# Linear attention as one stretch of 32 chunks, and a spiking layer with three groups under way

**Profile.** One profiled execution on the slowest core, in us unless ns is written; L12 is line 12 of the kernel. 1 busy time (PEld: TensorE's weight loads), 2 busy tenths in 40 slices (PEclk: granted clock), 3 DMA queues, 4 the chain that ended last, 5 costly groups with the idle time before them and its releaser, 6 DMA issues. The chain is left out here.

```text
span 10916.7 us, 121217 instructions
## 1 busy us (share of the span) xinstructions
PE 8477.2 (78%) x42366; PEld 4632.5 (42%) x42478; DVE 5884.0 (54%) x11351; ACT 4352.7 (40%) x7535; POOL 2290.3 (21%) x2066
## 2 busy tenths in 40 slices
PE   4877585976989889889887788788787799656565
PEld 1222253642333356456543444444344344344444
DVE  6777331025677466346436678655443656555554
ACT  3666231112555555235325466442111344333332
POOL 1100112021111011001002244230000010276766
PEclk8888676977999899999987898788777899888887
DMA  3221231112221000000000000000000333365656
GB/s 64 45 46 27 50 78 61 62 54 41 40 40 32 13 13 2 9 13 2 9 0 13 1 1 1 1 10 0 5 0 6 58 52 50 88 193 176 191 178 187
DMA packets 243489, 521.61 MB, mean 48 GB/s; under 512 B 55051, under 2 KB 94837, under 8 KB 241431
## 3 DMA queue, kind: packets, MB, share of 16 engines
q1 hardware_dynamic: 154887, 232.49, 10.7%
q0 software_dynamic: 88064, 282.15, 8.7%
HBM read 425.31 MB, written 75.53 MB: 46 GB/s over the span
## 5 line engine op out<-in xcount | busy, mean ns | idle before, releaser
L818 ACT ACTIVATE probs<-scores 128x1024 f32<-128x1024 f32 (+4 forms) x960 | 868.4, 937 | 887.4 <-PE scores L695 629.1
L907 DVE TENSOR_REDUCE row_max<-ring 128x1 f32<-128x512 f32 (+3 forms) x1792 | 1025.2, 626 | 248.9 <-PE ring L669 223.1
L695 PE MATMUL scores<-query_stack,key_stack 99*128 99x512 bf16 (+3 forms) x2816 | 851.3, 394 | 164.6 <-DVE levels L929 77.5
L3347 POOL DMA_INDIRECT r_got<-in_L_ffn_tables,r_pick_now x832 | 817.8, 983 | 328.1 <-issue 245.2
L3472 PE MATMUL r_psum_y<-r_diagonal,r_got 128*128 128x128 f32 x4096 | 578.0, 310 | 374.8 <-ACT r_diagonal L3529 374.8
L715 PE MATMUL outputs<-probs,head_values 128*32 128x512 f32 (+3 forms) x5632 | 783.7, 631 | 101.8 <-ACT probs L815 98.9
L3472 PEld LDWEIGHTS r_psum_y<-r_diagonal,r_got 128*128 128x128 f32 x4096 | 561.5, 224 | 436.3 <-ACT r_diagonal L3529 430.7
L815 ACT ACTIVATE probs<-levels,quant 128x1024 f32<-128x1024 uint8 x512 | 612.7, 1234 | 333.2 <-DVE levels L929 329.9
L929 DVE TENSOR_SCALAR levels<-scores 128x1024 uint8<-128x1024 f32 x512 | 607.5, 1219 | 181.8 <-PE scores L695 150.0
L669 PE MATMUL ring<-key_stack,query_stack 96*128 96x512 bf16 (+3 forms) x1792 | 609.6, 383 | 62.1 <-DMA key_stack<-normed_parts 40.0
L3281 DVE TENSOR_TENSOR_SCAN state<-decay,added 128x1024 f32<-128x1024 f32 x256 | 571.0, 2270 | 32.4 <-ACT decay L3239 32.4
(11 more groups left out here) (617 smaller groups left out, 15714.8 us busy)
## 6 DMA issues: line engine op xcount, KB each, us to landing
joined_heads<-heads_out SPq DMA_DIRECT2D x512, 32.0 KB, 2.0
expert_w<-in_L_ffn_w SPq DMA_DIRECT2D x16, 1024.0 KB, 11.0
r_got<-in_L_ffn_tables,r_pick_now POOLq DMA_INDIRECT x832, 3.7
quant_parts<-parts SPq DMA_DIRECT2D x48, 256.0 KB, 5.3
query_stack<-quant_parts SPq DMA_DIRECT2D x48, 256.0 KB, 8.7
key_stack<-quant_parts SPq DMA_DIRECT2D x48, 256.0 KB, 8.0
query_stack<-cross_parts SPq DMA_DIRECT2D x48, 256.0 KB, 8.8
normed_parts<-parts SPq DMA_DIRECT2D x48, 256.0 KB, 5.0
```

What stands on the lines that cost most here:

```text
L695: last = nc.tensor.matmul(out[:, off:GROUP], keys, q_stack[0:rows, h, half * GROUP + off:(half + 1) * GROUP], start=True, stop=not edge)
L818: nc.scalar.activation(dst, s_ps[0:k_rows, 2 * (e % 2):2 * (e % 2) + 2, off:GROUP], ACT.Exp, scale=scale).then_inc(probs_ready, 1)
L907: nc.vector.reduce_max(row_max[:, i, qt, at:at + 1], src[:, 0:cols], AX.X).then_inc(ring_read, 1)
L3347: nc.gpsimd.indirect_dma_start(out=b["got"][:, n, :], out_offset=None, in_=b["tables"], in_offset=bass.IndirectOffsetOnAxis(ap=b[picks][:, ...
```

**Starting point.**

| what | value |
|---|---|
| time, median of 3 runs | 10916.18 us (10889.77 to 10919.7) |
| profiled execution, its own time | 10918.54 us |
| its span | 10916.7 us |
| granted TensorE clock, mean | 0.846 |
| TensorE busy | 8477.2 us (78%) |
| VectorE busy | 5884.0 us (54%) |
| ScalarE busy | 4352.7 us (40%) |

**Reference program.**

```python
def _L2_ffn_ref(x, W_fc, W_proj):                 # spiking
    h = jnp.square(jax.nn.relu(jnp.einsum('bsd,fd->bsf', x, W_fc)))     # f = 1024
    y = jnp.einsum('bsf,df->bsd', h, W_proj)
    def step(mem, _):
        reset = spike_fn(mem - 1.0)                # (u > 0)
        mem_new = 0.9 * mem + y - reset * 1.0
        return (mem_new, spike_fn(mem_new - 1.0))
    _, spks = jax.lax.scan(step, jnp.zeros_like(y), None, length=5)
    return jnp.sum(spks, axis=0) / 5

def _L3_attn_ref(x, ...):                          # linear attention, 16 heads of 16, 4 kv heads
    q, k, v = x @ Wq + bq, (x @ Wk + bk) @ Wc @ We, (x @ Wv + bv) @ Wc @ We
    ...                                            # heads, k and v repeated
    qf, kf = elu(q) + 1.0, elu(k) + 1.0
    kv_cum = jnp.cumsum(jnp.einsum('bhsf,bhsd->bhsfd', kf, v), axis=2)
    num = jnp.einsum('bhsf,bhsfd->bhsd', qf, kv_cum)
    den = jnp.einsum('bhsf,bhsf->bhs', qf, jnp.cumsum(kf, axis=2))[..., None] + 1e-6
    y = x + (num / den) @ Wo + bo                  # heads back together
    return (y - mean(y)) / jnp.sqrt(var(y) + 1e-5) * gamma + beta

x = _layernorm(x + _L2_ffn_ref(x, ...))
x = _layernorm(x + _L3_attn_ref(x, ...))
```

**Modification.** The spiking layer gets one function, `spiking_step`, with one block for three groups: the products of group g, the spikes of group g - 1, and the norm of group g - 2. Of the norm, the mean stands after the third hidden product, the variance after the seventh, and the spreading of the root after the fourth drive step. Hidden products get four PSUM banks for two, the norm two for four; the drive's loop is turned round (hidden slices outside), and the division by the number of steps goes into the norm's sum.

Linear attention becomes one block for all four batches. `linear_order` lists all steps; each engine walks this list and does its own. A chunk has five places between its parts, where the next batch's features and the last batch's closing stand. Features, rows of keys and values have two buffers, products two banks for three, outputs one for two, and all else (`sums`, `spread`, features, projection, norm) shares a ring of four banks in the order of the list. Spreading is a transpose for a product with the identity. The first norm's mean goes into the weights by `centre_products`, ahead of the block.

```diff
-        with nc.Fori(0, BATCH) as b:
-            linear_features(chip, b, wq, bq, wkv, bkv, wc, wk, wkv_up, q_f, k_f, k_rows, v_rows)
-            linear_chunks(chip, q_f, k_f, k_rows, v_rows, ot)
-            with banks(nc, "norm_psum", [P, 8, GROUP], F32) as norm_ps:
-                add_norm(chip, [bass.ds(b * SEQ + j * GROUP, GROUP) for j in range(HALVES)], norm_ps, bias=bo,
-                         product=(wo, lambda j, r: ot[:, r, j * GROUP:(j + 1) * GROUP]), affine=(affine[:, 0, :], affine[:, 1, :]))
+        centre_products(chip, [wo], [bo])
+        linear_stretch(chip, {...}, q_f, k_f, k_rows, v_rows, ot)
+
+RING = 4
+
+def linear_order():
+    plan = {}
+    def put(place, *steps):
+        plan.setdefault(place, []).extend(steps)
+    slot = 5
+    for m in range(BATCH):
+        at = slot * TILES * (m - 1)
+        for j in range(HALVES):
+            put(at + 2 * j, ("down", m, j))
+            put(at + 5 + 2 * j, ("latent", m, j))
+        for i in range(FEATURES):
+            start = at + 10 + 5 * (i // 2) + 3 * (i % 2)
+            put(start, ("job", m, i))
+            put(start + 1, ("low", m, i))
+            put(start + 2, ("feature", m, i))
+            if i in (2, 3):
+                put(start + 2, ("value_rows", m, i - 2))
+    for b in range(BATCH):
+        for j in range(HALVES):
+            at = slot * (TILES * b + 4 * j + 7)
+            for c in range(FC):
+                put(at + 1 + 2 * c, ("y", b, j, c))
+                put(at + 2 + 2 * c, ("y_sum", b, j, c))
+            for r in range(2):
+                if r:
+                    put(at + 6 + 13 * r, ("mean", b, j, r))
+                put(at + 7 + 13 * r, ("centre", b, j, r))
+                put(at + 10 + 13 * r, ("var", b, j, r))
+                put(at + 11 + 13 * r, ("recip", b, j, r))
+                put(at + 13 + 13 * r, ("rstd", b, j, r))
+                put(at + 15 + 13 * r, ("scale", b, j, r))
+    order, chunks = [], TILES * BATCH
+    for n in range(min(plan) // slot, max(plan) // slot + 1):
+        live = lambda k, step_: [step_] if 0 <= k < chunks else []
+        extra = [plan.get(slot * n + p, []) for p in range(slot)]
+        order += live(n, ("products", n, 0)) + live(n, ("products", n, 1)) + extra[0] + live(n, ("mask", n, 0)) + live(n, ("products", n, 2))
+        order += live(n, ("mask", n, 1)) + live(n, ("products", n, 3)) + live(n, ("add_state", n)) + live(n, ("mask", n, 2)) + extra[1] + live(n, ("mask", n, 3))
+        order += live(n - 1, ("outputs", n - 1)) + live(n, ("state", n)) + live(n - 1, ("raw", n - 1)) + extra[2] + live(n - 2, ("sums", n - 2))
+        order += live(n - 2, ("inverse", n - 2)) + extra[3] + live(n - 2, ("wide", n - 2)) + live(n - 3, ("spread", n - 3)) + live(n - 3, ("out", n - 3)) + extra[4]
+    return [s for s in order if not (s[0] in ("add_state", "state") and s[1] % TILES == TILES - 1)]
+
+def linear_stretch(chip, w, q_f, k_f, k_rows, v_rows, ot):
...
+                def ring_bank(s):
+                    if ring[s] < RING:
+                        return bank(s)
+                    kind, m, *rest = in_ring[ring[s] - RING]
...
+                    elif kind == "sums":
+                        pe.wait_ge(inverse_ready, m + 1)
+                    elif kind == "spread":
+                        pe.wait_ge(out_done, m + 1)
...
+                    return bank(s)
+                for s in order:
+                    kind = s[0]
+                    if kind == "products":
+                        _, n, g = s
+                        m, c, k = n // TILES, n % TILES, KV_HEADS * n + g
...
+                        if k >= 2:
+                            pe.wait_ge(masked_ready, k - 1)
+                        nc.tensor.matmul(product_ps[:, k % 2, :]..., k_f[own(g), m % 2, chunk(n)], q_f[own(g), m % 2, :, chunk(n)],
+                                         start=True, stop=True).then_inc(products_ready, 1)
...
-        def group(now, following):
...
-            if now is not None:
-                add_norm(chip, [group_slice(now)], norm_ps, ready=lambda _, c: total[:, c, :])
-        group(None, 0)
-        with nc.Fori(0, GROUPS - 1) as g:
-            group(g, g + 1)
-        group(GROUPS - 1, None)
+            spiking_step(chip, b, None, None, 0)
+            spiking_step(chip, b, None, 0, 1)
+            with nc.Fori(2, GROUPS) as g:
+                spiking_step(chip, b, g - 2, g - 1, g)
+            spiking_step(chip, b, GROUPS - 2, GROUPS - 1, None)
+            spiking_step(chip, b, GROUPS - 1, None, None)
+
+def spiking_step(chip, b, closing, spiking, driving):
...
+        @block.tensor
+        def _(pe):
...
+            for n in range(ic):
+                if driving is not None:
+                    drive_hidden(n)
+                if closing is not None and n == 2:
+                    mean()
+                if closing is not None and n == 6:
+                    variance()
+            for n in range(ic):
+                if driving is not None:
+                    drive(n)
+                if closing is not None and n == 3:
+                    spread()
...
+        @block.vector
+        def _(dve):
...
+            closes = {0: close_sum, 2: close_centre, 4: close_root} if closing is not None else {}
+            if spiking is not None:
+                copy(y, y_ps[:, :, :]).then_inc(y_taken, 1)
+            for s in range(SPIKE_STEPS):
+                if s in closes:
+                    closes[s]()
...
+            if closing is not None:
+                close_scale()
```

More of the change, by code:

```diff
@@ L1632, in _ @@
                 nc.vector.tensor_scalar(bq[:, 1, :], bq[:, 0, :], 1.0, None, ALU.add).then_inc(set_, 1)
-                nc.vector.memset(k_rows[:, :, :, :], 0.0).then_inc(set_, 1)
-                nc.vector.memset(v_rows[:, :, :, HEAD + 1:], 0.0).then_inc(set_, 1)
-                nc.vector.memset(v_rows[:, :, :, HEAD:HEAD + 1], 1.0).then_inc(set_, 1)
+                nc.vector.memset(k_rows[:, :, :, :, :], 0.0).then_inc(set_, 1)
+                nc.vector.memset(v_rows[:, :, :, :, HEAD + 1:], 0.0).then_inc(set_, 1)
@@ L1636, in _ @@
+                nc.vector.memset(v_rows[:, :, :, :, HEAD:HEAD + 1], 1.0).then_inc(set_, 1)
                 dve.wait_ge(set_, 4)
[L1637 to L1642 removed]
@@ L1645, in linear_features @@
-def linear_features(chip, b, wq, bq, wkv, bkv, wc, wk, wkv_up, q_f, k_f, k_rows, v_rows):
+        centre_products(chip, [wo], [bo])
+        linear_stretch(chip, {"wq": wq, "bq": bq, "wkv": wkv, "bkv": bkv, "wc": wc, "wk": wk, "wkv_up": wkv_up, "wo": wo, "bo": bo, "affine": affine},
+                       q_f, k_f, k_rows, v_rows, ot)
+RING = 4
[39 more added lines that the diff above has]
+    return [s for s in order if not (s[0] in ("add_state", "state") and s[1] % TILES == TILES - 1)]
@@ L1647, in linear_features @@
+FEATURES = 4 + REPEAT * HALVES
+def linear_stretch(chip, w, q_f, k_f, k_rows, v_rows, ot):
     nc = chip.nc
     part = lambda j: slice(j * GROUP, (j + 1) * GROUP)
[L1650 to L1653, removed]
@@ L1654, in linear_features @@
-    jobs = queries[:4] + keys + rows + queries[4:]
-    with ExitStack() as ctx:
[L1656 to L1674, removed]
+    chunk = lambda n: slice(n % TILES * P, (n % TILES + 1) * P)
@@ new lines, in linear_stretch @@
+    own = lambda g: slice(SLOT * g, SLOT * g + HEAD)
+    per = PER_HALF
+    order = linear_order()
+    ring = {s: r for r, s in enumerate(s for s in order if s[0] in ("down", "latent", "job", "sums", "spread", "y", "mean", "var", "rstd"))}
+    in_ring = {r: s for s, r in ring.items()}
+    summed_by = {s: FC * (k + 1) for k, s in enumerate(s for s in order if (s[0] == "y_sum" and s[3] == FC - 1) or (s[0] == "scale" and s[3] == 0))}
+    closing = {(kind, *s[1:]): k + 1 for kind in ("centre", "recip") for k, s in enumerate(s for s in order if s[0] == kind)}
@@ L1675, in _ @@
             @block.tensor
             def _(pe):
[L1677 to L1703, removed]
+                def ring_bank(s):
+                    if ring[s] < RING:
+                        return bank(s)
+                    kind, m, *rest = in_ring[ring[s] - RING]
+                    if kind == "down":
+                        pe.wait_ge(kv_ready, HALVES * m + rest[0] + 1)
+                    elif kind == "latent":
+                        pe.wait_ge(latents_copied, HALVES * m + rest[0] + 1)
+                    elif kind == "job":
+                        pe.wait_ge(features_ready, FEATURES * m + rest[0] + 1)
+                        if rest[0] in (2, 3):
+                            pe.wait_ge(rows_copied, HALVES * m + rest[0] - 1)
+                    elif kind == "sums":
+                        pe.wait_ge(inverse_ready, m + 1)
+                    elif kind == "spread":
+                        pe.wait_ge(out_done, m + 1)
+                    elif kind == "y":
+                        j, c = rest
+                        pe.wait_ge(summed, summed_by[("y_sum", m, j, FC - 1)] - (FC - 1 - c))
```

(206 more changed lines are left out.)

317 lines of the change are left out of this document (170 added, 147 removed).

**Predicted.** The prediction took waits between engines around TensorE to bound both stages. Savings of 62 us (spiking) and 150 us (linear attention), less 6 us of setup, made some 205 us off 10916: 10715 us, likely between 10640 and 10800.

**After the run.** New time over old: 0.9845, so faster.

The changed kernel took 10746.74 us (median of 4 runs, 10728.63 to 10769.41) against 10917.94 us (4 runs of before): a ratio of 0.9845, 95% interval 0.9821 to 0.9869, 171 us less. The profiled execution took 10734.41 us, its span is 10731.0 us.

What follows compares the result with a forecast made beforehand.

Steps and rivals of the forecast that it cites:

- The spiking group: Spiking layer: a group falls from 44.4 us to an estimated 35 us: 28 products, about 5 norm steps, and a barrier.
- the layer's saving: Spiking layer: six looped groups save 9 us each and the ends 5 to 10, about 62 us.
- the hiding of the norm: Spiking layer: the norm, 16 us a group with products standing still, goes between the products of a later group.
- Both bound by waits between engines around TensorE, not by any engine's total work: Spiking layer and linear attention: waits between engines set the time; a spiking group had TensorE busy 37.0 of 44.4 us.
- linear attention's sum: Linear attention: 412 us of TensorE work, about 35 us at the ends, plus 15 to 20%: 520 us.
- 15 to 20% for ring waits and a clock below full: Linear attention: allowance added to TensorE's work and the lone first features and last closing, reaching 520 us.
- The 670 us of before: Linear attention before the change: four batches in series at 167 us each, 670 us.
- the forecast 150: Linear attention: saving of 150 us, from 670 us to 520 us, before setup.
- the 6 us of setup: Setup gives back 6 us of the saving.
- the forecast's 7853: Linear attention before the change: the first batch's last mask at about 7853 us, from a chunk period of 10.3 us.
- The four-bank ring: Linear attention: with in-order engines, it could stall every chunk and keep TensorE at its lower level, the stage taking 860 us.
- The feared case: Linear attention: stalls every chunk, TensorE's 412 us become 824, kernel about 11045 us; chance of a slower kernel 0.03.

**Why the prediction held in direction and range, and what it had too large.**

The kernel became 171 us faster (ratio 0.9845, 0.9821 to 0.9869); 205 us had been forecast, 10715 us with a range of 10640 to 10800, and 10746.74 us was measured. The main cause is the one that was named: features and closings of linear attention run between the chunks of another batch, and the spiking norm runs between the products of a later group. Linear attention fell from 676.0 to 574.4 us, and with the steps between the chunks taken out it was back at 675.4 us. Of those 101 us, 68 are the same TensorE instructions running faster (busy 558.8 us, then 490.8, at a granted clock of 0.73, then 0.81) and 33 are idle time gone. The spiking layer fell from 385.8 to 317.0 us, and with its norm put behind the products it took 361.1 us.

- The spiking group was forecast at 35 us for 44.4 and came to 34.0; the layer's saving at 62 us and came to 68.8. The size was right, the reason given was half of it. The forecast gave all of it to the hiding of the norm. With the norm exposed again in the joined block a group took 39.2 us, so half of the saving does not need the hiding. As the traces read, that half is the sum of the norm having left the chain, with a barrier less, and a mean and a variance that ran faster at a higher granted clock (the variance 1.95 us at 1.00 for 3.58 us at 0.50).
- "Both bound by waits between engines around TensorE, not by any engine's total work" does not hold for linear attention. TensorE was busy 578 of its 676 us before and 491 of 574 after, and putting back the work that the change removed from it (a transpose for a product with the identity, the first norm's mean) lengthened the changed layer by 67 us, with TensorE busy 66 us longer. With the batches in series the same work was worth 43 us. The forecast had no term for this removed work, nor for the 42 us that the new block lost when run in series with the old work (718.1 us for 676.0). In series the two nearly cancel (675.4 us for 676.0); that a sum without either came near is luck.
- The step that failed is a size in linear attention's sum: "15 to 20% for ring waits and a clock below full", about 73 us over 412 us of TensorE work and 35 us at the ends, 520 us in all. From its first projection to its end the layer took 556 us: TensorE was idle for 66 and busy for 490, which at a granted clock of 0.82 is some 400 us of work at full pace (an estimate, busy time times clock). So waits, ends and clock took some 156 us where the sum had 108. The 670 us of before were 664, so the stretch saved 108 us for the forecast 150; the 6 us of setup came as forecast (6.3). (A chunk period of 10.3 us puts the first batch's last mask at 7859 us and not at the forecast's 7853. The trace does have it at 7853, as the first chunks came faster; the slip is 2 us a batch.) The four-bank ring was not what cost the most: the waits that ended as a bank was read out and came free were 7.5 us in two stops and 4.1 in one. TensorE's longest waits, 38.3 us in 18 stops, were for masks that stood in VectorE's order behind the closing's affine and other steps. With the first two masks moved ahead of them the stops fell to 10.8 us and the layer to 549.6 us, so some 25 of the 36 us between 520 and 556 were these stops; the kernel took 10709.99 us. Table loads of ScalarE, 1.28 us each, had no share that shows: with the root left out, so that 13 of 14 loads fell away, the layer took 574.2 us.
- The larger part of the 156 us, some 90 by the same estimate, is the granted clock, which rose from 0.72 to 0.81 and not further. It didn't rise when most of the stops before the masks were gone (0.80); two runs of the same code had 0.81 and 0.78, so a smaller rise would not show. What holds it there is open.
- The feared case, TensorE at its lower level throughout and the kernel near 11045 us, did not come: of its two levels, 1.2 and 2.4 GHz, a mean of 0.81 means the higher one for most of the stretch.

How a stop and the lower level go together shows in three neighbouring stretches of the changed linear attention (start and end, length, TensorE's busy time with its count, granted clock, DMA share, GB/s): after one in which TensorE was busy 3.67 of 8 us, it worked without a gap at half the clock. Cut this way, not every gap shows it: after 8 us with 3.87 us busy, from 7921 us on, the next 8 had a clock of 0.91.

```profile
7881.00:7889.00 8.00, 3.67 (x11) 0.82 0.00 0
7889.00:7897.00 8.00, 8.00 (x24) 0.50 0.00 0
7897.00:7905.00 8.00, 8.00 (x20) 0.83 0.00 0
```

The Trainium skill, "TensorE: Matmul & The Clock Gate", section "HAM oscillation — how this bites in real kernels", tells of a kernel whose matmuls fall back to the lower clock after each wait and pay for it again in the work that follows. These three stretches agree (0.50 after the gap); the layer's mean, 0.80 with the stops before the masks mostly gone and 0.81 with them, does not follow these stops alone.

**What to carry to other kernels.**

When steps of several stages share in-order engines, look at what stands ahead of the step that the busiest engine waits for: moving two masks ahead of unrelated VectorE work gave another 25 us without any work removed. Count the busiest engine's own work as well as its waits: work taken from TensorE was worth 43 us with the batches in series and 67 us interleaved (49 and 63 by the kernels' times). Price the new form of the loop, too; run in series with the old work, the new block cost 42 us, of which the share of its fewer banks was not measured.

**What the runs showed of the hardware that was not expected.**

- A chunk's pair of products on 16 rows took 1.13 us in some places and 2.08 us in others, and the variance's 16 small products 1.95 us or 3.58 us, in each case the faster at a granted clock of 1.00 and the slower at 0.50. The variance's own wait was alike in both (2.11 and 2.04 us); ahead of the slower one stood another stop, of 2.13 us, which ended 4.7 us before it began.
- The same code of linear attention took 574.4 us in one run and 590.4 us in another, at granted clocks of 0.81 and 0.78 and with alike stops before the masks (38.3 and 37.5 us), while the spiking layer, where its code was the same, repeated within 1.3 us (315.7 to 317.0).
- The mean granted clock of linear attention did not follow TensorE's stops before the masks: 0.81 with 38.3 us of them, 0.80 with 10.8 us.
